# Expert results fetched to dead memory and added by GpSimd, with a new order of work around the second attention

## What was changed

The fetches for all 16 tiles become plain ones. Their targets `y_in` lie in the two weight buffers that the finished expert stage no longer reads. GpSimd then adds both choices to X, group by group. In GpSimd's program the fetches are spread over earlier places and each group is added before its statistics are due. The statistics of the last three groups move from steps 4, 7, 11 to 5, 10, 15. At the exit of the expert stage VectorE does tile 0's sum, statistics and rows ahead of `acc(2)` and one `shared_h`, and `acc(3)` comes after `front(2, ...)`. SyncE loads seven small tables after the store of X. ScalarE gets one small Exp ahead of the attention.

```diff
-STATS_AT = {1: 2, 4: 3, 7: 4, 11: 5}
+STATS_AT = {1: 2, 5: 3, 10: 4, 15: 5}
...
-        y_in = gone_g[:, 0:6 * D].rearrange("p (i d) -> p i d", i=6)
+        y_in = [w[:, 0:16 * D].rearrange("p (i c d) -> p i c d", i=8, c=TOPK) for w in (gone_g, gone_u)]
...
-            def add_y(c, group):
-                for i in range(*FILLED[group]):
-                    pool.indirect_dma_start(X[:, i, :], None, y_rows,
+            def fetch_y(i):
+                group = max(g for g, (lo, _) in enumerate(FILLED) if lo <= i)
+                if group >= 3 and i == FILLED[group][0]:
+                    pool.wait_ge(y_fetched[group % 3], y_before(group))
+                for c in range(TOPK):
+                    pool.indirect_dma_start(y_in[i // 8][:, i % 8, c, :], None, y_rows,
                                             bass.IndirectOffsetOnAxis(ap=slots[:, c * NT + i:c * NT + i + 1], axis=0),
-                                            bounds_check=NB * P - 1, oob_is_err=True, compute_op=ALU.add
-                                            ).then_inc(y_fetched[group % 3], 16)
+                                            bounds_check=NB * P - 1, oob_is_err=False).then_inc(y_fetched[group % 3], 16)
+
+            def add_y(group):
+                lo, hi = FILLED[group]
+                pool.wait_ge(y_fetched[group % 3], y_before(group) + 32 * (hi - lo))
                 pool.wait_ge(s["acc_done"], 2 if group < 4 else GRP)
+                y = y_in[lo // 8][:, lo % 8:lo % 8 + hi - lo, :, :]
+                link(pool.tensor_tensor(X[:, lo:hi, :], X[:, lo:hi, :], y[:, :, 0, :], ALU.add))
+                pool.tensor_tensor(X[:, lo:hi, :], X[:, lo:hi, :], y[:, :, 1, :], ALU.add).then_inc(s["x_filled"], 1)
...
-            for i in range(3):
-                for c in range(TOPK):
-                    fetch_y(c, i, y_in[:, 2 * i + c, :], 0 if i == 0 else 1)
-            add_first(2)
+            for i in range(4):
+                fetch_y(i)
             kv_copy(0)
-            add_second(2)
+            fetch_y(4)
+            fetch_y(5)
+            add_y(2)
+            tile(0, 0)
+            fetch_y(6)
+            third_rows(2)
+            tile(1, 1)
             pool.wait_ge(s["down_done"], GRP)
             pool.memset(bias_parts, 0.0)
-            tile(0, 0)
-            third_rows(2)
-            tile(1, 1)
-            add_first(3)
+            fetch_y(7)
+            add_y(3)
             tile(2, 0)
-            add_second(3)
+            fetch_y(8)
+            third_rows(3)
             tile(3, 1)
-            third_rows(3)
-            add_first(4)
+            for i in range(9, 12):
+                fetch_y(i)
             tile(4, 0)
-            add_second(4)
+            add_y(4)
+            fetch_y(12)
             tile(5, 1)
             third_rows(4)
-            add_first(5)
             tile(6, 0)
-            add_second(5)
+            for i in range(13, NT):
+                fetch_y(i)
             tile(7, 1)
+            add_y(5)
+            tile(8, 0)
             third_rows(5)
-            tile(8, 0)
...
+            act.activation(rs[0][:, 0:1], warm[:, 0:1], ACT.Exp)
             q_copy(1, NU0, 0)
...
-            acc(2)
             filled(0)
             dve.wait_ge(s["ln_stats"], 2 * NT + 1)
             moments(0, 1)
             shared_h(9)
             variance(0, 1)
             first_guess(0, 1)
-            shared_h(10)
             for _ in range(3):
                 refine(0, 1)
             third_rows(0, 1)
+            shared_h(10)
+            acc(2)
             shared_h(11)
             front(1, NU0, 0)
-            acc(3)
             filled(1)
...
             front(2, NU0 + 1, 1)
+            acc(3)
```

More of the change, by code:

```diff
@@ L388, in _ @@
             sp.wait_ge(s["down_done"], GRP)
[L389 to L393, removed]
             ctx_again(2)
@@ L400, in _ @@
                 expert_weights(e)
+            ctx_again(E1 + 2)
             sp.wait_ge(s["ln_stats"], 3 * NT)
             sp.dma_start(x_mid.rearrange("(i p) d -> p i d", p=P), X[:, :, :]).then_inc(s["x_mid_stored"], 16)
-            ctx_again(E1 + 2)
+            for dst, src in ((b2r[:, :, :], "b2r"), (earlier[:, :], "earlier"), (sums, "sums"), (base, "base"),
+                             (limit, "limit"),
+                             (lanes, "lanes"), (blocks, "blocks")):
+                sp.dma_start(dst, io[src]).then_inc(s["b2r_loaded"], 16)
             ctx_again(E1 + 3)
@@ L568, in _ @@
                 fetch_rows(b)
[L570 to L573, removed]
-            def add_y(c, group):
-                for i in range(*FILLED[group]):
-                    pool.indirect_dma_start(X[:, i, :], None, y_rows,
+            def fetch_y(i):
[4 more added lines that the diff above has]
+                    pool.indirect_dma_start(y_in[i // 8][:, i % 8, c, :], None, y_rows,
                                             bass.IndirectOffsetOnAxis(ap=slots[:, c * NT + i:c * NT + i + 1], axis=0),
-                                            bounds_check=NB * P - 1, oob_is_err=True, compute_op=ALU.add
-                                            ).then_inc(y_fetched[group % 3], 16)
-            def add_first(group):
+                                            bounds_check=NB * P - 1, oob_is_err=False).then_inc(y_fetched[group % 3], 16)
+            def add_y(group):
+                lo, hi = FILLED[group]
+                pool.wait_ge(y_fetched[group % 3], y_before(group) + 32 * (hi - lo))
                 pool.wait_ge(s["acc_done"], 2 if group < 4 else GRP)
[L584 to L589, removed]
+                y = y_in[lo // 8][:, lo % 8:lo % 8 + hi - lo, :, :]
+                link(pool.tensor_tensor(X[:, lo:hi, :], X[:, lo:hi, :], y[:, :, 0, :], ALU.add))
+                pool.tensor_tensor(X[:, lo:hi, :], X[:, lo:hi, :], y[:, :, 1, :], ALU.add).then_inc(s["x_filled"], 1)
             def third_rows(group):
@@ L1828, in filled @@
                 lo, hi = FILLED[group]
-                dve.wait_ge(y_fetched[group % 3], y_before(group) + 32 * (hi - lo))
                 if group < 2:
-                    pair = y_in[:, 2 * lo:2 * hi, :].rearrange("p (i c) d -> p i c d", c=2)
+                    dve.wait_ge(y_fetched[group % 3], y_before(group) + 32 * (hi - lo))
                     for c in range(TOPK):
-                        dve.tensor_tensor(X[:, lo:hi, :], X[:, lo:hi, :], pair[:, :, c, :], ALU.add
-                                          ).then_inc(s["x_filled"], 1)
-                        dve.wait_ge(s["x_filled"], 2 * group + c + 1)
+                        link(dve.tensor_tensor(X[:, lo:hi, :], X[:, lo:hi, :], y_in[0][:, lo:hi, c, :], ALU.add))
+                else:
+                    dve.wait_ge(s["x_filled"], group - 1)
                 stats(lo, hi)
```

## What the kernel has to compute

```python
x = x + attn0(layernorm(x), ctx)                 # 16 heads, 32 sequences of 64
x = x + moe0(layernorm(x))                       # shared expert + 2 of 7 routed experts per token
x = x + mha_lstm_ffn(layernorm(x), ctx)          # two attentions (ctx, causal self), 64-step LSTM, FFN
x = x + moe1(layernorm(x))                       # top-1 of 8 experts, with a capacity

def moe0(x):                                     # the stage whose exit is changed
    shared_out = expert(x, shared_gate, shared_up, shared_down)
    combined = sum(expert(xf, wg[e], wu[e], wd[e]) * weights[:, e:e + 1] for e in range(7))
    return shared_out + combined                 # weights are nonzero for two experts per token
```

## Where the time went without the edit

| | |
|---|---|
| Median of 3 runs | 708.97 us (708.14 to 717.68) |
| The profiled execution | 716.91 us, span 715.0 us |
| TensorE busy | 600.5 us (84%) |
| VectorE busy | 380.9 us (53%) |
| ScalarE busy | 321.2 us (45%) |
| GpSimd busy | 267.9 us (37%) |
| Granted TensorE clock, mean | 0.865 of full speed |

### One profiled run, no edit

The page is one execution under the profiler, slowest core; times in us unless marked ns, Lnnn a source line. Parts: engine busy times, 40 slices in busy tenths (PEclk is TensorE's granted clock), DMA queues, the critical chain, the costliest instruction groups (busy, mean ns, idle before and its releaser), DMA issues.

```text
span 715.0 us, 15986 instructions
## 1 busy us (share of the span) xinstructions
PE 600.5 (84%) x5894; PEld 504.1 (70%) x5894; DVE 380.9 (53%) x997; ACT 321.2 (45%) x945; POOL 267.9 (37%) x479
## 2 busy tenths in 40 slices
PE   6899876599999585919069989899999999998993
PEld 2687764499998463707047767679999999855882
DVE  4799657544543675427069996822333333352452
ACT  1899842056664254606138875632333333310220
POOL 3747612444422454743718211000004043305673
PEclk9999987699999857657659995995999999988997
DMA  6802010022221233112113300000000010041110
GB/s 196 263 20 67 18 44 8 23 59 69 64 58 35 62 93 61 43 22 68 22 41 98 69 10 6 2 1 1 1 9 22 8 24 12 13 95 49 58 52 21
DMA packets 45181, 33.74 MB, mean 47 GB/s; under 512 B 7775, under 2 KB 41057, under 8 KB 44850
## 3 DMA queue, kind: packets, MB, share of 16 engines
q1 hardware_dynamic: 38354, 24.84, 12.4%
q0 software_dynamic: 6752, 7.88, 5.3%
HBM read 24.39 MB, written 9.10 MB: 47 GB/s over the span
## 4 chain that ended last, share of the span: by engine, by line
PE 63%; DVE 15%; issue 7%; POOL 6%; DMA 4%; ACT 3%; POOLq 0%; DVEq 0%; ACTq 0%; SPq 0%
PE SC L1170 7%; PE SC L964 5%; PE MI L798 5%; PE PT L788 5%; PE PT L982 4%; POOL X L577 3%; PE SC L779 3%; DMA X<-y_rows,slots 3%; PE SC L1273 3%; PE SC L1132 2%; PE SC L1083 2%; PE PT L1138 2%; PE SC L1088 2%; PE SC L1093 2%; PE PT L903 2%
## 5 line engine op out<-in xcount | busy, mean ns | idle before, releaser
L798 PEld LDWEIGHTS MI<-vblk,PTs 128*64 128x64 f32 x1536 | 54.9, 151 | 12.8 <-issue 2.9
L798 PE MATMUL MI<-vblk,PTs 128*64 128x18 f32 x1536 | 59.4, 222 | 4.6 <-ACT big L1360 1.7
L788 PE MATMUL PT<-ident,sc 128*128 128x128 f32 x384 | 61.0, 310 | 0.0
L473 POOL TENSOR_TENSOR mean<-st 128x4 f32<-128x4 f32 (+2 forms) x9 | 3.7, 413 | 150.5 <-DVE st L1912 146.9
L559 POOL DMA_INDIRECT wu<-x_rows,fetch x38 | 38.0, 1000 | 55.8 <-PE PT L953 32.7
L1340 ACT ACTIVATE vblk<-PJ 64x64 f32<-64x64 f32 x192 | 42.9, 223 | 34.4 <-PE MI L798 19.4
L1350 ACT ACTIVATE PTs<-PT 128x512 f32<-128x512 f32 x96 | 53.1, 595 | 9.1 <-PE PT L788 7.5
L1170 PE MATMUL SC<-Hall,lw 128*128 128x32 f32 x378 | 55.1, 284 | 1.3 <-DVE Hall L1944 1.2
L1170 PEld LDWEIGHTS SC<-Hall,lw 128*128 128x128 f32 x378 | 50.2, 202 | 7.7 <-DVE Hall L1944 5.9
L1937 DVE SCALAR_TENSOR_TENSOR ab<-th 128x64 f32<-128x64 f32 x64 | 14.7, 229 | 75.7 <-ACT th L1518 75.7
L1518 ACT ACTIVATE th<-SC 128x96 f32<-128x96 f32 x64 | 16.1, 251 | 85.9 <-PE SC L1170 84.9
(11 more groups left out here) (360 smaller groups left out, 1601.5 us busy)
## 6 DMA issues: line engine op xcount, KB each, us to landing
y_rows<-wg SPq DMA_DIRECT2D x38, 64.0 KB
kvs<-in_ctxT SPq DMA_DIRECT2D x32, 64.0 KB, 1.9
w1s<-in_e1w SPq DMA_DIRECT2D x8, 256.0 KB
w2s<-in_e1w SPq DMA_DIRECT2D x8, 256.0 KB
wg<-in_wg SPq DMA_DIRECT2D x1, 1408.0 KB, 5.9
wu<-in_wu SPq DMA_DIRECT2D x1, 1408.0 KB, 8.7
wd<-in_wd SPq DMA_DIRECT2D x2, 512.0 KB, 7.2
x_rows<-wg SPq DMA_DIRECT2D x4, 256.0 KB, 3.5
```

The lines of the kernel that those rows point to most:

```text
L788: last = pe.transpose(PT[:, h, c * P:c * P + P], sc[p][:, 8 * h + 2 * c:8 * h + 2 * c + 2, :], ident[:, :])
L798: last = pe.matmul(MI[S * b:S * b + S, 18 * c:18 * c + 18], PTs[p][:, c, S * b:S * b + S], vblk[v][:, c, b, :, :], start=True, stop=True)
```

## Timing with the edit

The kernel now needs 7.4% less time.

The changed kernel took 660.66 us as the median of 3 runs (655.51 to 661.16), against 708.97 us before. The ratio is 0.9262, with a 95% interval of 0.9131 to 0.9393; it is one of means, and the two medians alone give 0.932. Some executions of a kernel are a few per cent longer, at a lower clock, and ratios leave these out on either side, while medians are over all runs.

What follows compares the result with a forecast made beforehand. The prediction held VectorE and TensorE nearly always busy in the second attention except for three stops on the path that sets the end. Stops, clock and exit summed as 709 - 46.5 - 8 - 2 = 652 us, range 637 to 670 us.

Steps and rivals of the forecast that it cites:

- the 46.5 us of TensorE's stops: Second attention: TensorE's waits for VectorE's next scores, 38.0 and 8.5 us, lie on the path that sets the end.
- a plain fetch is cheap, needs no order between its two choices and can run ahead: GpSimd's fetches for the second attention: 1.0 us of issue each, no wait for X, many steps ahead; this removes the wait.
- a risk for the rows behind them: Second attention: later statistics leave a group's first row, needing about 6.8 us, about two steps of 4.4 us.
- GpSimd's sums, an estimated 21 us: Sums added to GpSimd: 0.8 us per tile and choice, 21 us for 13 tiles, in time GpSimd spent idle.
- the first row of a group is ready 6.8 us after its statistics: Second attention: first row about 6.8 us after the statistics, TensorE wanting it after about two steps of 4.4 us.
- one stop of 2 us at most: Second attention: with the later statistics, TensorE makes no stop for a group's first row, or one of 2 us at most.
- the clock gives 8 us: Second attention: without stops some low-clock stretches that follow them vanish; only 8 us counted.
- a tile takes 13 us at the low clock instead of 9: Second attention: at the lower clock TensorE sets the pace, advancing a tile in about 13 us instead of 9.
- The low stretch that the prediction took to come without any stop: Second attention: one low-clock stretch came without any stop, so only 8 us was counted for the clock.
- the exit gives 2 us: Exit of the expert stage: the earlier tile 0 and the early Exp give about 2 us more.
- The way to the other side: GpSimd, slowed by an always busy VectorE, falls behind with sums and rows; new stops eat the gain, for 712 us.

## Looking back

### Why the prediction was right, and which terms were mis-sized

**The main cause: the later statistics, which gave the fetches time.** The changed kernel took 660.66 us against 708.97 us, ratio 0.9262 (0.9131 to 0.9393). In the kernel before, VectorE waited 49.2 us, in three stops, for expert results to be summed into X; in the changed kernel 1.2 us. With only the steps of the statistics moved from 4, 7 and 11 to 5, 10 and 15, and nothing else, the waits fell to 9.5 us and the kernel took 678.69 us, 0.9465 of the kernel before (0.9342 to 0.9589). By the middle values that one line gives some seven tenths of the gain (0.0535 of 0.0738); the intervals allow about half to all of it. The kernel before asked for tiles 8 to 11 at 298.37 us and needed them at 298.80 us; the last four it needed 4.1 us before it asked. An 18.5 us chain that is started when its result is due is paid in full. With the steps moved alone, the same chain took 20.9 us and VectorE waited for 5.3 us of it.

**That the 46.5 us of TensorE's stops lie on the path that sets the end: right, somewhat too large.** The stops went: the waits for scores that made them up, 38.0 and 8.5 us, left no stop over 1.5 us. But TensorE's idle time in the attention fell by 39.7 us (57.0 to 17.3), not 46.5. A likely reason is that at the high clock VectorE sets the pace and TensorE idles a little: from 340 to 374 us of the changed kernel, at full clock, VectorE was busy 32.13 of 34 us and TensorE 31.26, while at the low clock, from 434 to 444 us of the kernel before, TensorE was busy 10.00 of 10 us and VectorE 7.18.

**That the change removes the wait because a plain fetch is cheap, needs no order between its two choices and can run ahead: the weakest step, since the size was right and the cause misplaced.** The prediction counted the later statistics only as a risk for the rows behind them, and they did most of the work. Plain fetches in the old places, at the old steps, left 43.4 us of the 49.2, and the kernel took 705.4 us (0.9868 of the kernel before, 0.9761 to 0.9975). The DMAs that add into X, in the new places and at the new steps, left 12.7 us, and the kernel took 670.81 us (0.9366). With the same exit on both sides the plain form took away about 11 us of waits in either case: 54.1 to 43.4 us in the old places, 12.7 to 1.2 us in the new ones. The later steps and the new order took away the rest, 43.4 to 1.2 us with plain fetches on both sides. A likely reason for the worth of the form is that both choices of a tile can go out early; with adding DMAs the second pass waits for the first and so stands right before the sum is needed. The Trainium skill says under "DMA: Bandwidth & Descriptors", in "Rules for kernel authors", that an accumulating DMA reads its destination and writes it later, with nothing holding the bytes in between, so that the earlier DMA's semaphore has to be waited for. By that rule the wait between the passes can't be left out; no run here tried to.

**That GpSimd's sums, an estimated 21 us, fit into idle time: they fit, and cost half.** The eight sums took 9.8 us in all, 1.27 us for 128 x 512 as a rule. The Trainium skill gives 4497 ns for a GpSimd add of 2048 columns ("GPSIMD Engine Reference", "Elementwise — side-by-side cycle accounting"). By that figure one of 512 would be about 1.1 us, an estimate; the trace's 1.27 us is near it. The estimate of 0.8 us per tile and choice had been read from another operation, a subtraction and multiplication tile by tile.

**That the first row of a group is ready 6.8 us after its statistics, with one stop of 2 us at most: the stop was nearly right, the 6.8 us too short.** The 6.8 us had been counted from GpSimd's first operation on the statistics, which in the kernel before came 8.4 us after VectorE began them. Counted like that the changed kernel took 7.8 to 7.9 us in its three late groups, and from the end of the statistics of tiles 8 to 11 to their first row 10.2 us (301.8 to 312.0 us). TensorE waited once for such a row, 2.2 us.

**That the clock gives 8 us: half of what it gave.** The same matmuls of the attention kept TensorE busy for 149.1 us at a mean granted clock of 0.89, against 165.3 us at 0.74 before: 16.2 us. After each of the two long stops the granted clock read 0.5, the lower level of 1.2 GHz, while TensorE was at work again, from 317 to 324 us and from 361 to 374 us. In the changed kernel the stretches from 274 to 304 us and from 340 to 374 us stand at 1.00, the level of 2.4 GHz. The Trainium skill describes the same pattern in "TensorE: Matmul & The Clock Gate", "HAM oscillation — how this bites in real kernels": a wait for a DMA lets the clock drop and the next piece of work starts slow. The trace agrees, with the wait for the DMAs handed on to TensorE by VectorE. That a tile takes 13 us at the low clock instead of 9 was right: from one layout of keys by VectorE to the second after it were 9.0 us at full clock (412.34 to 421.34 us of the kernel before) and 13.1 us at the low one (431.73 to 444.83 us). The low stretch that the prediction took to come without any stop follows a wait of TensorE's of 1.73 us. Most of the clock's gain did not come with the later statistics alone: from the first fetch of expert results to the LSTM TensorE was busy 181.2 us in the kernel before, 172.8 to 176.3 us in the three other kernels with the later statistics, and 164.9 and 166.7 us in two traces of the changed kernel. Its idle time there fell from 66.5 us to 24.9 to 33.5 us in those three, and was 24.8 and 21.9 us in the changed kernel.

**How the sum came so near.** It gave 652.5 us (written as 652), 8.2 us below the median. Two of its terms were off by 6.8 us too much for the stops and 8.2 us too little for the clock, and that they all but cancelled was luck. What is left comes nearly all from the start of the sum: the terms were read from a traced execution of 716.91 us and taken off the median of 708.97 us. From trace to trace the kernel became 56.1 us shorter, where the terms make 56.5: the attention and the exit gave 58.0 us, and the exit began 2.1 us later.

**That the exit gives 2 us: so it did in its own stretch, 26.8 to 24.7 us.** Alone, in the kernel before, the new exit made no difference that could be measured (0.9917, 0.9793 to 1.0041): VectorE then waited 54.1 us for X instead of 49.2, as the statistics were reached sooner than their data.

**The way to the other side, a GpSimd that falls behind with sums and rows, did not come about.** The latest sum held VectorE up by 1.2 us.

What the new order of GpSimd's program gives by itself is settled less firmly. With the old order, plain fetches and the new steps the kernel took 670.85 us, and the changed kernel beside it 662.13 us; the waits differ by 6.5 us (7.9 and 1.4), while the intervals of the two ratios overlap. SyncE's later tables weren't tried alone, and neither was the new order with the statistics at their old steps, so whether asking earlier would do as much as needing later is open.

### What to carry to other kernels

When an engine waits for a transfer, compare the time at which it was issued with the time at which the wait began, before looking at how long it takes. If the two coincide, first move the consumer back or the request forward, as far as the pipeline has slack; here one line, which moved the consumer, did some seven tenths of the work, and moving the request alone was not tried. Then choose the form of transfer that can be issued whole and early (all operands into dead memory, and a short sum on an idle engine) over one with ordered passes, and count with each stop the slow clock that may follow it.

### What the runs showed of the hardware beyond what was expected

The last step of the gain was one of clock more than of idling. With GpSimd's old order of work, plain fetches and the later statistics, TensorE was busy 8.1 us more and idled 3.0 us more, from the first fetch to the LSTM, than in the changed kernel beside it; against the first trace of the changed kernel it was busy 9.9 us more and idled 0.1 us more. Whether the 6.5 us of waits between them brought the lower clock is not shown, since the clock also differs between two executions of one kernel, as follows.

A low stretch came behind a short stop, and not each time. After VectorE prepared the parts of the LSTM's bias, TensorE had waited 1.73 us for `kexp`, the keys that VectorE lays out for the scores. The kernel before, at full clock up to there, first TensorE's timeline, then stretches:

```profile
427.82 0.46 PE L761 MATMUL PJ<-xnT,wat 128*128 128x128 f32 x2 [1.73 <-DVE kexp L1623]
...
429.83 1.97 PE L788 MATMUL PT<-ident,sc 128*128 128x128 f32 x8
...
424.00:434.00 10.00, 8.27 (x113) 5.96 (x110) 8.22 (x17) 5.66 (x15) 0.82 (x3) 0.77 0.03 8
434.00:444.00 10.00, 10.00 (x104) 8.38 (x104) 7.18 (x8) 5.57 (x13) 1.93 (x6) 0.50 0.02 7
```

the changed kernel, in the same order:

```profile
374.70 0.46 PE L761 MATMUL PJ<-xnT,wat 128*128 128x128 f32 x2 [1.73 <-DVE kexp L1624]
...
376.58 1.87 PE L788 MATMUL PT<-ident,sc 128*128 128x128 f32 x8
...
374.00:384.00 10.00, 9.30 (x118) 7.51 (x119) 7.75 (x10) 4.53 (x12) 0.82 (x3) 0.64 0.03 8
```

and the changed kernel in its second trace:

```profile
376.84 0.46 PE L761 MATMUL PJ<-xnT,wat 128*128 128x128 f32 x2 [1.74 <-DVE kexp L1624]
...
378.72 1.09 PE L788 MATMUL PT<-ident,sc 128*128 128x128 f32 x8
```

In the first two the clock fell to 0.50 and the group of eight transposes took 1.97 and 1.87 us instead of 1.09. In the third, the same kernel as the second, the same wait left the clock at 1.00. Of the eight traces here seven have this wait, and in six of them the clock fell behind it. So such a wait can be followed by a low stretch, but doesn't settle it; no kernel without the wait was tried.

An adding DMA held GpSimd for 1.56 us, a plain one for 1.00 us. From issue to landing it was 3.3 us in the kernel before, where 26 of 32 were adding, and 2.8 us in the changed kernel, where all were plain (medians). For a pair of choices that is 1.1 us of GpSimd's time less, and the sums give back 0.75 us for each tile (9.8 us for 13 tiles).
